# Third layer of a four-layer transformer on eight cores: q, k and v copied within SBUF, the negative maximum as an operand row, values turned by full transposes

**Trace summary.** How to read it: one execution, slowest core, us unless ns; L and a number is a source line. 1 busy time by engine, 2 the same in 40 slices (tenths; PEclk the granted TensorE clock), 3 DMA queues, 4 the chain that set the end, 5 groups by cost and what they waited for, 6 DMA issues and landing times.

```text
span 1094.0 us, 15375 instructions; the slowest of 8 cores (1083.7 to 1094.0 us)
## 1 busy us (share of the span) xinstructions
PE 950.8 (87%) x6162; PEld 546.5 (50%) x6162; DVE 664.6 (61%) x1090; ACT 516.2 (47%) x906; POOL 208.4 (19%) x211
## 2 busy tenths in 40 slices
PE   1867999999879997899999889994699999985977
PEld 1552222222458874122222278883688878862336
DVE  4645899995383765799999084740611474746723
ACT  1422487878632542467877833511032143342653
POOL 2006720000020003750000000003790000004830
PEclk9977999999999997999999999996555799995998
DMA  7264420000320046621000053029210400045400
GB/s 160 63 203 131 134 88 2 1 2 1 82 92 1 1 90 199 177 83 34 1 1 2 1 155 36 1 83 171 81 58 1 119 34 1 14 125 161 112 1 12
DMA packets 33883, 74.20 MB, mean 68 GB/s; under 512 B 5587, under 2 KB 9887, under 8 KB 33812
## 3 DMA queue, kind: packets, MB, share of 16 engines
q1 hardware_dynamic: 28020, 56.01, 19.1%
q0 software_dynamic: 5792, 17.21, 6.8%
HBM read 56.74 MB, written 16.31 MB: 67 GB/s over the span
## 4 chain that ended last, share of the span: by engine, by line
PE 62%; DVE 17%; DMA 11%; SPq 4%; ACT 3%; issue 2%; POOL 1%; DVEq 0%; POOLq 0%; ACTq 0%
PE ps L1408 14%; PE ps L1663 11%; PE ps L1649 10%; DVE maxima L1254 7%; PE ps L1620 6%; DMA k_stack<-parts_scratch 3%; PE ps L1533 3%; PE ps L1759 3%; PE ps L1761 3%; PE ps L1760 3%; PE ps L1394 2%; DMA parts_scratch<-parts 2%; SPq L605 2%; ACT prob L992 2%; PE ps L1547 1%
## 5 line engine op out<-in xcount | busy, mean ns | idle before, releaser
L1254 DVE TENSOR_REDUCE maxima<-ps 128x2 f32<-128x1024 f32 x288 | 340.2, 1221 | 85.5 <-PE ps L1620 85.0
L992 ACT ACTIVATE prob<-ps 128x512 f32<-128x512 f32 x576 | 313.9, 598 | 145.4 <-PE ps L1649 143.6
L1663 PE MATMUL ps<-prob,V 128*32 128x512 f32 (+1 forms) x1280 | 175.7, 568 | 0.5 <-ACT prob L992 0.4
L1649 PE MATMUL ps<-q_stack,k_stack 118*128 118x512 bf16 x512 | 160.5, 386 | 9.2 <-ACT prob L992 6.1
L1620 PE MATMUL ps<-k_stack,q_stack 54*128 54x512 bf16 x608 | 98.2, 394 | 19.9 <-DMA k_stack<-parts_scratch 11.8
L1649 PEld LDWEIGHTS ps<-q_stack,k_stack 118*128 118x128 bf16 x512 | 36.4, 97 | 153.6 <-ACT prob L992 132.5
L1011 ACT ACTIVATE hid<-ps 128x512 f32<-128x512 f32 (+1 forms) x63 | 35.7, 567 | 89.6 <-PE ps L1408 78.1
L1620 PEld LDWEIGHTS ps<-k_stack,q_stack 54*128 54x128 bf16 x608 | 24.6, 94 | 93.4 <-issue 41.5
L1759 PE MATMUL ps<-w_hi,hid_hi 128*128 128x288 f32 x234 | 71.3, 305 | 0.0
L1760 PE MATMUL ps<-w_hi,hid_lo 128*128 128x288 f32 x234 | 69.0, 295 | 0.0
L1761 PE MATMUL ps<-w_lo,hid_hi 128*128 128x288 f32 x234 | 69.0, 295 | 0.0
(11 more groups left out here) (177 smaller groups left out, 1674.3 us busy)
## 6 DMA issues: line engine op xcount, KB each, us to landing
k_stack<-parts_scratch SPq DMA_DIRECT2D x48, 216.0 KB
q_stack<-parts_scratch SPq DMA_DIRECT2D x32, 216.0 KB
ada_tile<-ada_w SPq DMA_DIRECT2D x3, 1944.0 KB
raw<-w_fc POOLq DMA_DIRECT2D x12, 432.0 KB, 4.7
parts_scratch<-parts SPq DMA_DIRECT2D x16, 288.0 KB
raw<-w_fc POOLq DMA_DIRECT2D x12, 384.0 KB, 5.1
raw<-w_qkv SPq DMA_DIRECT2D x8, 432.0 KB, 12.0
heads_scratch<-stage SPq DMA_DIRECT2D x6, 504.0 KB
```

Of the source, the lines that this page charges most:

```text
L992: nc.scalar.activation(prob[:, turn % 2, k], ps[:, u % 3], ACT.Exp, scale=ATTN_SCALE).then_inc(exp_done, 1)
L1254: nc.vector.reduce_max(dst, ps[:, bank:bank + 2], AX_X).then_inc(aux_free, 1)
L1649: ins = nc.tensor.matmul(ps[:, u % 3, j * width:(j + 1) * width], k_stack[0:SROWS, head, kc * P:(kc + 1) * P], q_of(l, slice(0, SROWS), he ...
L1663: ins = nc.tensor.matmul(ps[TILE_HEADS * j:TILE_HEADS * (j + 1), 7, 0:width], V[:, kc, head * VW:head * VW + TILE_HEADS], prob[:, turn % 2 ...
```

**Old kernel.**

| what | before |
|---|---|
| median of 3 runs | 1104.4 us |
| profiled execution: span of its slowest core | 1094.0 us |
| PE busy, of the span | 950.8 us (87%) |
| DVE busy | 664.6 us (61%) |
| ACT busy | 516.2 us (47%) |
| third layer: stores of the staged chunks are issued | 728.8 to 743.4 us |
| third layer: maxima, scores on PE | 770.0 to 787.5 us |
| third layer: maxima, 8 reductions on DVE | 18.0 us busy, mean 2286 ns |
| third layer: loop, first scores to the last scores | 791.2 to 855.2 us |

**Task.**

```python
# third layer, cut to its attention (scores over the heads of one token)
qkv = x @ qkv_w + qkv_b
qkv = qkv.reshape(n, t, 3, H, DH)
q, k, v = (qkv[:, :, 0], qkv[:, :, 1], qkv[:, :, 2])
attn = jnp.einsum('nthd,ntkd->nthk', q * scale, k)
attn = jax.nn.softmax(attn, axis=-1)
out = jnp.einsum('nthk,ntkd->nthd', attn, v)
...
ada = jax.nn.silu(c) @ ada_w + ada_b
shift_msa, scale_msa, gate_msa, shift_mlp, scale_mlp, gate_mlp = jnp.split(ada, 6, axis=1)
x = x + gate_msa[:, None, :] * _attention(_modulate(_layernorm(x), shift_msa, scale_msa), qkv_w, qkv_b, proj_w, proj_b)
x = x + gate_mlp[:, None, :] * _mlp(_modulate(_layernorm(x), shift_mlp, scale_mlp), fc1_w, fc1_b, fc2_w, fc2_b)
```

**Change tried.** The staged chunks hold (channel, head) rows now, and each goes from SBUF to SBUF by four DMAs of SyncE per piece; the order of the tensors is q, k, v. GpSimd no longer loads them; it waits for v only. The values are turned after the maxima, with 32 full 128 by 128 transposes that take all four groups, into eight PSUM banks. The negative maxima are written by four DMAs into a 27th row of q, against a row of ones in k, in place of a transpose, a copy and the second matmul of each score tile. The scores of all four groups are issued together, one signal per step, and wait for both exponentials of the step before. The host orders the columns of the projection to match. The diff is cut to its core.

```diff
@@ -140,15 +140,25 @@
 GROUP = 4
 QUARTER = T // GROUP
 GB = QUARTER // TT
-C_LOADS = [(0, 0, NH), (1, 0, NH), (2, 0, 10), (2, 10, NH)]
 SETS = GB // 4
 C_ORDER = [0, 4, 1, 5, 2, 6, 3, 7]
-ROUNDS = 4
-
-
-def c_last(what, h1):
-
-    return (what * NH + h1 - 1) // C_HEADS
+ROUNDS = 8
+
+
+def c_chunk_blocks(e):
+
+    out, at_ = [], C_HEADS * e
+    while at_ < min(C_HEADS * (e + 1), 3 * NH):
+        what, h0 = divmod(at_, NH)
+        n = min(NH - h0, C_HEADS * (e + 1) - at_)
+        out.append((what, h0, n, HD * (at_ - C_HEADS * e)))
+        at_ += n
+    return out
+
+
+C_BLOCKS = [c_chunk_blocks(e) for e in range(C_CHUNKS)]
+C_PIECES = [16 * GROUP * sum(b[0] == what for blocks in C_BLOCKS for b in blocks) for what in range(3)]
+NEG_ROW = HD + MASKS
...
             def cross_loads():
 
                 for g in range(GROUP):
-                    rows = slice(TILE_HEADS * g + HD, TILE_HEADS * g + HD + MASKS)
-                    for w, tile in enumerate((c_k, c_q)):
-                        sp.dma_start(tile[rows], masks_dram[w].unsqueeze(1).broadcast_to([MASKS, NH, QUARTER])).then_inc(c_masks_loaded, 16)
+                    for w, tile, n in ((0, c_k, MASKS + 1), (1, c_q, MASKS)):
+                        rows = slice(TILE_HEADS * g + HD, TILE_HEADS * g + HD + n)
+                        sp.dma_start(tile[rows], masks_dram[w, 0:n].unsqueeze(1).broadcast_to([n, NH, QUARTER])).then_inc(c_masks_loaded, 16)
                 for e in range(C_CHUNKS):
                     sp.wait_ge(c_half0_staged, e + 1)
                     sp.wait_ge(c_half1_staged, e + 1)
-                    r0 = C_HEADS * HD * e
-                    sp.dma_start(qkv_dram[r0:r0 + C_ROWS[e]], stage[e][0:C_ROWS[e]]).then_inc(c_stored[e], 16)
-                sp.wait_ge(c_scores_ready, 2 * TT)
+                    for what, h0, n, r0 in C_BLOCKS[e]:
+                        tile = (c_q, c_k, c_v)[what]
+                        for g in range(GROUP):
+                            sp.dma_start(tile[TILE_HEADS * g:TILE_HEADS * g + HD, h0:h0 + n],
+                                         stage[e][r0:r0 + HD * n, g * QUARTER:(g + 1) * QUARTER]).then_inc(c_loaded[what], 16)
+                sp.wait_ge(c_max_done, TT)
+                for g in range(GROUP):
+                    row = c_q[TILE_HEADS * g + NEG_ROW:TILE_HEADS * g + NEG_ROW + 1].rearrange("o h (i b) -> o (h i) b", b=GB)
+                    sp.dma_start(row, cross_neg[:, g * GB:(g + 1) * GB]).then_inc(c_neg_loaded, 16)
+                sp.wait_ge(c_scores_ready, TT)
...
-            def cross_loads():
-
-                tiles_, n = (c_v, c_q, c_k), 0
-                source = qkv_dram.rearrange("(h d) n -> d h n", d=HD)
-                for what, h0, h1 in C_LOADS:
-                    while n <= c_last(what, h1):
-                        pool.wait_ge(c_stored[n], 16)
-                        n += 1
-                    for g in range(GROUP):
-                        pool.dma_start(tiles_[what][TILE_HEADS * g:TILE_HEADS * g + HD, h0:h1],
-                                       source[:, what * NH + h0:what * NH + h1, g * QUARTER:(g + 1) * QUARTER]).then_inc(c_loaded[what], 16)
-
-                pool.wait_ge(c_loaded[2], 32 * GROUP)
...
-                    cross_loads()
+
+                    pool.wait_ge(c_loaded[2], C_PIECES[2])
...
+                nc.scalar.activation(c_exp[0:SADA], cT[0:SADA], ACT.Exp, scale=-1.0).then_inc(c_chain, 1)
                 for r in range(ROUNDS):
-                    g0, b0 = 2 * (r // 2), r % 2 * GB // 2
                     act.wait_ge(c_turned_ready, r + 1)
-                    dst = cross_v[:, g0 * GB * VW:(g0 + 2) * GB * VW].rearrange("p (g b c) -> p g b c", g=2, c=VW)[:, :, b0:b0 + GB // 2, 0:HD]
-                    nc.scalar.copy(dst, ps[:, 6:8, 0:GB // 2 * HD].rearrange("p g (b c) -> p g b c", c=HD)).then_inc(c_values_done, 1)
-                for e in range(C_CHUNKS):
-                    act.wait_ge(c_stored[e], 16)
-                nc.scalar.activation(c_exp[0:SADA], cT[0:SADA], ACT.Exp, scale=-1.0).then_inc(c_chain, 1)
-                act.wait_ge(c_neg_ready, 1)
-                nc.scalar.copy(neg_rows[:], ps[:, 0, 0:P]).then_inc(c_neg_done, 1)
+                    dst = cross_v[:, 0:BLOCKS * VW].rearrange("p (g b c) -> p g b c", g=GROUP, c=VW)[:, :, 4 * r:4 * r + 4, 0:HD]
+                    src = ps[:, r].rearrange("p (b g c) -> p g b c", g=GROUP, c=TILE_HEADS)[:, :, :, 0:HD]
+                    nc.scalar.copy(dst, src).then_inc(c_values_done, 1)
+                for what in range(3):
+                    act.wait_ge(c_loaded[what], C_PIECES[what])
 
                 for n in range(TT + 3):
                     if n < TT:
                         for u in (2 * n, 2 * n + 1):
-                            act.wait_ge(c_scores_ready, u + 1)
+                            act.wait_ge(c_scores_ready, n + 1)
                             if n >= 2 and u % 2 == 0:
                                 act.wait_ge(c_pv_done, n - 1)
-                            bank = 2 * (u % 2)
-                            nc.scalar.activation(cross_prob[:, n % 2, 2 * (u % 2):2 * (u % 2) + 2], ps[:, bank:bank + 2], ACT.Exp,
-                                                 scale=ATTN_SCALE).then_inc(c_exp_done, 1)
+                            gs = slice(2 * (u % 2), 2 * (u % 2) + 2)
+                            nc.scalar.activation(cross_prob[:, n % 2, gs], ps[:, gs], ACT.Exp, scale=ATTN_SCALE).then_inc(c_exp_done, 1)
...
-                for e in (4, 5):
-                    dve.wait_ge(c_stored[e], 16)
+                for what in range(3):
+                    dve.wait_ge(c_loaded[what], C_PIECES[what])
                 nc.vector.memset(heads_n[:], 0.0).then_inc(dve_chain, 1)
...
                     def turn_values(r):
 
+                        pe.wait_ge(c_max_done, TT - 1 if r < 4 else TT)
                         if r == 0:
-                            pe.wait_ge(c_half0_staged, 1)
-                            pe.wait_ge(c_half1_staged, 1)
-                            pe.wait_ge(c_loaded[0], 16 * GROUP)
-                        else:
-                            pe.wait_ge(c_values_done, r)
-                        b0 = r % 2 * GB // 2
-                        for b in range(b0, b0 + GB // 2):
-                            for g in (2 * (r // 2), 2 * (r // 2) + 1):
-                                rows = slice(TILE_HEADS * g, TILE_HEADS * g + HD)
-                                ins = nc.tensor.transpose(ps[:, 6 + g % 2, (b - b0) * HD:(b - b0 + 1) * HD], block_of(c_v, g, b, HD),
-                                                          ident[rows, rows])
+                            pe.wait_ge(c_loaded[2], C_PIECES[2])
+                        for x in range(4):
+                            ins = nc.tensor.transpose(ps[:, r, x * P:(x + 1) * P], block_of(c_v, 0, 4 * r + x, P), ident[:])
                         ins.then_inc(c_turned_ready, 1)
...
-                    for r in range(ROUNDS):
-                        turn_values(r)
                     pe.wait_ge(c_masks_loaded, 32 * GROUP)
-                    pe.wait_ge(c_loaded[1], 16 * GROUP)
-                    pe.wait_ge(c_loaded[2], 32 * GROUP)
+                    pe.wait_ge(c_loaded[0], C_PIECES[0])
+                    pe.wait_ge(c_loaded[1], C_PIECES[1])
...
-                    pe.wait_ge(c_max_done, TT)
-                    nc.tensor.transpose(ps[:, 0, 0:P], cross_neg[:], ident[:]).then_inc(c_neg_ready, 1)
-
-                    def scores(u):
-
-                        n, pair = divmod(u, 2)
-                        if u == 0:
-                            pe.wait_ge(c_neg_done, 1)
-                            pe.wait_ge(c_pick_ready, 1)
-                            pe.wait_ge(c_pads_ready, 2)
-                        elif u >= 2:
-                            pe.wait_ge(c_exp_done, u - 1)
+                    for r in range(ROUNDS):
+                        turn_values(r)
+
+                    def scores(n):
+
+                        if n == 0:
+                            pe.wait_ge(c_neg_loaded, 16 * GROUP)
+                            pe.wait_ge(c_values_done, GROUP)
+                        else:
+                            pe.wait_ge(c_exp_done, 2 * n)
                         for x in range(4):
                             b = c_block(n, x)
-                            dst = [ps[:, 2 * pair + i, x * P:(x + 1) * P] for i in range(2)]
-                            for i in range(2):
-                                nc.tensor.matmul(dst[i], block_of(c_k, 2 * pair + i, b, HD + MASKS), block_of(c_q, 2 * pair + i, b, HD + MASKS),
-                                                 start=True, stop=False)
-                            for i in range(2):
-                                r0 = TILE_HEADS * (2 * pair + i)
-                                ins = nc.tensor.matmul(dst[i], pick[r0:r0 + GB, r0 + b:r0 + b + 1].broadcast_to([GB, P]),
```

(37 more changed lines are left out.)

**After the run.** Faster: a run takes 3.9% less time than it did.

The changed kernel took 1055.12 us in the median of 4 runs (1052.81 to 1060.34), the kernel before 1101.67 us in the median of 4 beside it (1097.36 to 1154.34). In some runs, the one of 1154.34 us among them, the cores of a die show a lower granted clock and the time is some per cent longer; the medians here include such runs and the ratios leave them out. The ratio is 0.9606, with a 95% interval of 0.9535 to 0.9677, so about 43 us less. The profiled execution took 1060.3 us, with a span of 1058.6 us on its slowest core.

The account below looks back on a forecast made before the run. TensorE was taken to idle until values and keys had been through DRAM, then to be busy throughout the loop at clock 0.50. 1104 - 15 - 15 = 1074 us, about 1070 with half a chance of higher clock; 8 in 10 between 1055 and 1084.

Parts of the forecast that it names:

- What stands ahead of the loop: Third layer before the loop: first scores start near 776 instead of 791.2 us, 15 us won.
- Loop: Scores, softmax and values: second matmul gone, four groups abreast, a step 6.1 us against 8.0, 15 us won.
- the rise of the clock: Denser loop: half a chance of a higher clock in part of it, making 1074 us about 1070.
- The wait for both exponentials: Loop: scores wait for two exponentials of 1.02 us, hidden under the other 3.9 us of TensorE's step.
- Loads: Direct copies of 3.5 MB at 223 GB/s take 16 us, end near 751; maxima start about 20 us earlier.
- Between maxima and loop: 32 full value transposes, 8.3 us, one part under the last maximum, stand between maxima and first scores.
- in their shadow: Ahead of the loop: the negative maxima travel hidden behind the 8.3 us of value transposes.
- The way to the slow side: Copies under half the loads' rate, transposes add 8 us, serial exponentials eat the loop's gain: 1108 us; slower 0.02.

**Why the prediction came near in its sum and missed in two terms.**

The forecast was 1070 us, 1055 to 1084, and the time 1055.1, at the lower edge. The direction was right. The main cause of the outcome is the loop of scores, exponentials and values, whose scores are now issued four groups abreast and without a second matmul: it shrank by 30.6 us, from 61.3 to 30.7 us in the mean of the cores, of 39.2 us in all. With only the old scores (two groups at a time, with the second matmul) put back in the changed kernel the loop took 61.3 us again, and the kernel 1089.0 us.

That the time fell inside the range was in part luck, as two errors went opposite ways. What stands ahead of the loop was to bring 15 us and brought 5.8 (9.5 less 3.7); the loop was to bring 15, and some 4 for the clock, and brought 30.6.

- **Loop, forecast 15 us and some clock, measured 30.6.** The pieces of a step were right at half clock (2.1 us of scores four abreast, 1.87 of values, two turns of 1.04). Two things were mis-sized. The step before was taken as the average over eight, 8.0 us, but the first steps lack the turns. The forecast set this average against a whole step of the new loop, 6.1 us; the values of two whole steps of the kernel before start 831.98 - 822.46 = 9.5 us apart (rows below). And the rise of the clock, given half a chance and a few microseconds, came on all cores: 0.56 to 0.88. By rows of both clocks, with the early steps counted at what they took, the new loop at half clock would last about 39 us, my estimate (2 x 4.18 + 5.03 + 4 x 6.11 + 1.03). That makes some 22 us the shorter work and some 8 us the clock; the two were not separated by a run, and why the clock rose is open. In the kernel with two groups at a time, four more full transposes in each step left it at 0.62, against 0.59 without.

```profile
822.46 1.87 PE ps L1547 x32
...
831.98 1.87 PE ps L1547 x32
```

- **What in the scores.** With the negative maximum still an operand row (no second matmul) but the scores issued two groups at a time, the loop took 49.7 us at a clock of 0.59 and the kernel 1074.9 us. So 11.6 us are the second matmul, priced with two groups abreast, and 19.0 us the four groups abreast, clock included: 16 matmuls of four groups take the 2.04 us that eight of two groups take. The Trainium skill, "TensorE: Matmul & The Clock Gate", section "Why this matters for your kernels", says that matmuls of few rows on distinct row groups run concurrently, and gives 3.07 times for four of them with 32 rows and 512 columns; these rows, of 27 rows and 128 columns, agree in kind, with twice the work in the same time from two groups to four.
- **The wait for both exponentials** of the step before was said to hide under the rest of TensorE's step. On the slowest core it does from the third step on: TensorE was busy without a gap from 796.4 to 812.8 us. In the first two steps there is nothing to hide it, 1.95 us each in the chain, and they start 4.18 us apart. At a clock of 1.00 the whole steps take 4.2 us as well. From this it follows, though no run tests it, that cheaper values or turns would no longer shorten the loop.
- **Loads, forecast 20 us, measured 9.5.** The step that failed is that the copies run at the 223 GB/s of the loads before and end near 751 us. SyncE issued 36 of them at 0.78 us one after the other, so the last went out at 758.6 us and landed at 762.3, and the rate was 112 to 119 GB/s. VectorE's wait for v, which the forecast named, put the maxima behind that last copy: with the wait moved behind the maxima the first maximum came 10.0 us sooner, and the kernel took 1047.1 us. The route did bring what was gained: through DRAM in the new order the first maximum came 8.8 us later. Moving the issue of the 12 copies of v to GpSimd brought 3.6 us for the first maximum and nothing that the kernel's time shows (1057.5 us), at 120 to 139 GB/s; so the queue on SyncE is not the only bound.
- **Between maxima and loop, forecast 6 us more** (first scores 7 us behind the end of the maxima, at 776 and 769, against 0.9 us before), **measured 3.7** to the first exponential. The transposes took part of it, 32 of them from 779.4 to 784.9 us. But the negative maxima did not travel in their shadow: four issues of 0.54 to 0.59 us, the last of which took 3.27 us from its start until its row had landed, ended at 786.6, behind the transposes, and held the first scores. With the transpose and copy of before put back into the changed kernel, and the old scores with them, the first exponential came 1.3 us sooner.
- **The way to the slow side**, copies at less than half the rate and exponentials that eat the loop's gain, came nearly true in its first half: 112 to 119 GB/s is just over half of 223. The maxima still started 9.5 us sooner, because nothing went through DRAM first, and the loop's gain was not eaten. By its own terms it adds up to 1104 + 8 = 1112 us, not to 1108.

The Trainium skill, "DMA: Bandwidth & Descriptors", section "Why a DMA increments its semaphore by 16 and not by 1", says that a copy is spread over the largest number of DMA engines, 16 at most, that divides the outer sizes of both sides. My estimate by that page: a copy of q, k or v within SBUF, 18 partitions on one side and a multiple of 18 on the other, uses nine of 16, 0.56. The rows show 0.42 and 0.43 of the engines' time, which does not speak against it; no run here tried another shape.

**What to carry to other kernels.**

When the time of a step is read from a loop's average, check how many of its steps are whole: here the average was 8.0 us and the whole step 9.5. Ask of matmuls with few rows how many run side by side, before asking how many there are; going from two to four abreast was worth 19.0 us, clock included, and dropping the second matmul of each tile 11.6 us. And a route without DRAM is only as early as the slowest of its issue queue and of the consumer that waits for all tensors at once: place each wait where its tensor is first used.

**What the runs showed of the hardware that was not expected.**

- TensorE stayed at a granted clock of 0.50 while its rows show it busy without a gap: 16.0 of 16.0 us with two groups of scores abreast and no second matmul, from 800 to 816 us (the row below). With four abreast it ran at 1.00 for 12.2 us, also without a gap.

```profile
800.00:816.00 16.00, 16.00 (x151) 12.82 (x147) 4.04 (x8) 5.27 (x6) 9.56 (x9) 0.50 0.01 1
```

- Scores of 27 rows hardly feel the clock: where they follow a pause of TensorE, the 16 matmuls of a step took 2.15 us at 1.00 (from 786.7 us) and 2.17 us at 0.50 (from 790.9 us), and without a pause 2.03 to 2.04 us at 1.00, while the values went from 1.87 to 1.01 us and a turn from 1.04 to 0.59. Their weight loads take 0.305 us each in the median at either level.
- A copy within SBUF to 18 partitions held SyncE for 0.78 us in the median whether it moved 36 or 126 KB, a store to DRAM 0.31 us, a copy into one partition 0.58 us. The same copies held GpSimd for 0.61 us in the median.
